# Softmax denominators formed once per pixel column, inverted in 64 columns and spread by a selection matmul

**Trace summary.** One profiled execution on the slowest core, in us unless ns is written; L12 is line 12 of the kernel. 1 busy time (PEld: TensorE's weight loads), 2 busy tenths in 40 slices (PEclk: granted clock), 3 DMA queues, 4 the chain that ended last, 5 costly groups with the idle time before them and its releaser, 6 DMA issues.

```text
span 708.2 us, 25262 instructions
## 1 busy us (share of the span) xinstructions
PE 495.6 (70%) x11378; PEld 281.7 (40%) x11378; DVE 480.2 (68%) x613; ACT 272.3 (38%) x432; POOL 237.7 (34%) x352
## 2 busy tenths in 40 slices
PE   0032595879569894689569894689578886799780
PEld 0030253435335452345335452345335543455440
DVE  2869638774885769494875769495858678734772
ACT  0680057224633184224633184125533174225220
POOL 2365008500761029300761038300852048302200
PEclk9999798999878997999878997899879997999995
DMA  6007307420585007820585008820584015511605
GB/s 135 1 0 163 80 8 144 101 57 5 116 186 121 4 21 176 176 55 4 111 184 129 3 20 187 172 48 5 127 187 111 4 34 124 125 26 26 145 15 118
DMA packets 28074, 61.19 MB, mean 86 GB/s; under 512 B 10912, under 2 KB 15168, under 8 KB 25920
## 3 DMA queue, kind: packets, MB, share of 16 engines
q1 hardware_dynamic: 23536, 57.29, 37.2%
q0 software_dynamic: 4096, 2.11, 1.7%
q10 hardware_dynamic: 336, 0.19, 0.1%
HBM read 17.08 MB, written 16.78 MB: 48 GB/s over the span
## 4 chain that ended last, share of the span: by engine, by line
PE 39%; DMA 17%; DVE 13%; issue 11%; SPq 9%; ACT 5%; POOL 2%; ACTq 0%; DVEq 0%; POOLq 0%
PE scores L1058 13%; PE scores L1080 13%; DMA quer<-q_temp 9%; DMA out<-x_all 5%; PE bank L1058 5%; DVE x_all L922 4%; SPq L461 3%; PE group L1093 3%; SPq L470 2%; POOL staged L373 2%; PE group L1097 2%; PE bank L1016 2%; DMA x_all<-in_x 2%; DMA highs<-in_L_conv_w_dwconv 1%; SPq L450 1%
## 5 line engine op out<-in xcount | busy, mean ns | idle before, releaser
L1080 PE MATMUL scores<-quer,keys 128*64 128x256 f32 x1024 | 145.1, 432 | 45.5 <-DMA quer<-q_temp 34.3
L1058 PE MATMUL scores<-stack,w_conv 64*32 64x512 f16 x4608 | 140.6, 395 | 0.0
L373 POOL TENSOR_TENSOR staged<-low_low,staged 128x256 f16<-128x256 f32 x32 | 28.3, 883 | 296.1 <-ACT staged L574 295.9
L657 ACT ACTIVATE probs<-scores 128x1024 f32<-128x1024 f32 x64 | 65.4, 1022 | 160.3 <-PE scores L1080 160.3
L1080 PEld LDWEIGHTS scores<-quer,keys 128*64 128x64 f32 x1024 | 77.5, 153 | 109.8 <-issue 47.2
L956 DVE RECIPROCAL inv_sum<-group 128x256 f32<-128x256 f32 x32 | 56.2, 1757 | 80.7 <-PE group L1097 80.7
L1058 PEld LDWEIGHTS scores<-stack,w_conv 64*32 64x32 f16 x4608 | 66.8, 95 | 71.9 <-issue 23.2
L373 POOL TENSOR_TENSOR staged<-sums,staged 128x256 f16<-128x256 f32 x64 | 75.0, 1191 | 0.0
L1058 PE MATMUL bank<-stack,w_conv 64*32 64x512 f16 (+1 forms) x2736 | 68.5, 346 | 0.5 <-issue 0.5
L426 POOL DMA_DIRECT2D quer<-q_temp x128 | 67.4, 531 | 0.0
L1058 PEld LDWEIGHTS bank<-stack,w_conv 64*32 64x32 f16 x2736 | 59.4, 92 | 13.7 <-issue 7.8
(11 more groups left out here) (122 smaller groups left out, 708.1 us busy)
## 6 DMA issues: line engine op xcount, KB each, us to landing
stack<-staged SPq DMA_DIRECT2D x96, 132.0 KB
x_all<-in_x SPq DMA_DIRECT2D x24, 512.0 KB, 7.3
out<-x_all SPq DMA_DIRECT2D x24, 512.0 KB, 6.5
keys<-q_unit SPq DMA_DIRECT2D x64, 64.0 KB
stack<-staged SPq DMA_DIRECT2D x32, 99.0 KB
x_all<-in_x SPq DMA_DIRECT2D x8, 384.0 KB, 10.8
out<-x_all SPq DMA_DIRECT2D x8, 384.0 KB, 8.1
quer<-q_temp SPq DMA_DIRECT2D x128, 16.0 KB
```

The costliest lines, as they stand in the source:

```text
L373: last = pool.tensor_tensor(low[:, band], whole, high[:, band], ALU.subtract)
L657: nc.scalar.activation(probs[:, u % 2], scores[u % 2][:, :, :, :], ACT.Exp).then_inc(exped, 1)
L1058: last = nc.tensor.matmul(bank[BANK_OF[name]][C * t:C * t + C, at:at + HW * rows], w_conv[2 * C * half:2 * C * half + 2 * C, split, pair, ...
L1080: last = nc.tensor.matmul(scores[s][N * y:N * y + N, w], keys_win[:, slot, 2 * w + y], quer_win[:, slot, :, 2 * w + y], start=True, stop=True)
```

**Starting point.**

| what | before |
|---|---|
| median of three runs | 713.84 us |
| profiled execution | 710.07 us, span 708.2 us |
| mean granted TensorE clock | 0.904 |
| TensorE (PE) busy | 495.6 us, 70% |
| VectorE (DVE) busy | 480.2 us, 68% |
| ScalarE (ACT) busy | 272.3 us, 38% |
| sums by the ones (L1097), 512 instructions | 41.3 us |
| weighing of values (L1093), 2048 instructions | 44.5 us |
| reciprocal (L956), 32 of 128x256 | 56.2 us, 1757 ns each |
| ScalarE copies from PSUM (L665, L666) | 556 ns for 480 columns, 192 ns for 32 |
| chain that ended last, by engine | PE 39%, DMA 17%, DVE 13% |

**Task.**

```python
ll, lh, hl, hh = _dwt_haar(group_norm(x))            # x: (8, 32, 128, 128) f32
filt = relu(conv1x1(relu(conv3x3([lh, hl], w_high1, groups=2)), w_high2))
v_inp = depthwise3x3(conv1x1(ll, w_qkv))[:, 2 * C:]
v = v_inp * filt + v_inp
q = windows(roll(ll, -4)).reshape(Bw, HEADS, hd, N)   # 8x8 windows: N = 64; HEADS = 4, hd = 8
qn = q / maximum(norm(q, axis=-2), 1e-12)
attn = (einsum('bhdn,bhdm->bhnm', qn, qn) + bias) * temperature
attn = softmax(attn, axis=-1)
out = conv1x1(roll(unwindow(einsum('bhdm,bhnm->bhdn', vv, attn)), 4), w_proj)
yh = relu(conv3x3([lh, hl, hh], w_highout, groups=3))
x = x + _idwt_haar(out, *split(yh))
```

**Modification.** The ones block is replaced by selection columns: unit's window pair and row half pick one PSUM row for each sum, so that all sums of a group lie in 128 partitions by 64 columns, each twice. `weigh` runs 16 matmuls of 64 columns for them instead of 4 of 256. ScalarE copies these 64 columns to SBUF and copies the 256 columns of weighted values unnormalised into `att`. VectorE floors and inverts 64 columns. Four matmuls of a 128x128 selection matrix (`place_sums`) spread the inverses over channels and windows in PSUM, and VectorE multiplies `att` by them. The spreading of group g stands on TensorE behind the weighing of unit 2g + 2, that of an image's last group behind the next image's sums of squares. ScalarE's copies for a group stand between two exponentials, and those of the last group ahead of the next image's squaring. The part of `merge_high` for the next group stands between VectorE's inverting and its multiplication.

```diff
+            def gather_group(img, g):          # ScalarE
+                act.wait_ge(weighted, UNITS * img.i + (2 * g + 2))
+                need(act, z_inverted, GROUPS * img.i + g)
+                nc.scalar.activation(z_sum[:, :], group[g % 2][:, 1, 0, :], ACT.Copy).then_inc(z_taken, 1)
+                nc.scalar.activation(att_group(g), group[g % 2][:, 0, :, :].rearrange("p w (r c) -> p w r c", c=WS),
+                                     ACT.Copy).then_inc(gathered, 1)
...
-                for u in range(UNITS):
-                    exp_unit(img, u)
+                exp_unit(img, 0)
+                exp_unit(img, 1)
+                for g in range(GROUPS - 1):
+                    exp_unit(img, 2 * g + 2)
+                    gather_group(img, g)
+                    exp_unit(img, 2 * g + 3)
+                gather_group(img, GROUPS - 1)
                 if nxt is not None:
                     wait_loads(act, img)
                     square(nxt)
...
+            def invert_sums(img, g):           # VectorE
+                n = GROUPS * img.i + g
+                dve.wait_ge(z_taken, n + 1)
+                nc.vector.tensor_scalar(z_raised[:, :], z_sum[:, :], Z_FLOOR, None, ALU.max).then_inc(att_step, 1)
                 dve.wait_ge(att_step, n + 1)
+                nc.vector.reciprocal(z_inv[:, :], z_raised[:, :]).then_inc(z_inverted, 1)
...
+            def normalise_group(img, g):
+                n = GROUPS * img.i + g
+                dve.wait_ge(z_placed, n + 1)
+                dve.wait_ge(gathered, n + 1)
+                dst = att_group(g)
+                nc.vector.tensor_tensor(dst, dst, group[g % 2][:, 1, :, :].rearrange("p w (r c) -> p w r c", c=WS),
                                         ALU.mult).then_inc(attended, 1)
...
+                merge_high(img, 0)
                 for g in range(GROUPS):
-                    merge_high(img, g)
-                    normalise_group(img, prev, g)
+                    invert_sums(img, g)
+                    if g + 1 < GROUPS:
+                        merge_high(img, g + 1)
+                    normalise_group(img, g)
...
-                for h in range(HEADS):         # TensorE, weigh
-                    last = nc.tensor.matmul(group[g % 2][32 * h:32 * h + 32, 1], z_ones[:, s, :], probs[:, s, :, h, :],
-                                            start=False, stop=(s == 1), skip_group_check=True)
+                for w in range(HC):
+                    for h in range(HEADS):
+                        last = nc.tensor.matmul(group[g % 2][32 * h:32 * h + 32, 1, 0, :], z_ones[:, s, w, :],
+                                                probs[:, s, w, h, :], start=False, stop=(s == 1 and w == HC - 1),
+                                                skip_group_check=True)
...
+            def place_sums(img, g):
+                pe.wait_ge(z_inverted, GROUPS * img.i + (g + 1))
+                pe.wait_ge(gathered, GROUPS * img.i + (g + 1))
+                for w in range(HC):
+                    last = nc.tensor.matmul(group[g % 2][:, 1, w, :], z_spread[:, w, :], z_inv[:, :],
+                                            start=(w == 0), stop=True, skip_group_check=True)
+                last.then_inc(z_placed, 1)
...
                 square_sums(img, 0)
                 square_sums(img, 1)
+                if prev is not None:
+                    place_sums(prev, GROUPS - 1)
...
                     weigh(img, u)
+                    if u >= 2 and u % 2 == 0:
+                        place_sums(img, u // 2 - 1)
```

More of the change, by code:

```diff
@@ L65 @@
 W_FLOOR = 1e-30
+Z_FLOOR = 1e-36
+Z_ROWS = 4 * HC
 BANK_OF = {"ss_0": 0, "ss_1": 1, "v_0": 2, "hh_0": 3, "mean": 6, "h1_0": 4, "h1_1": 5, "v_1": 0, "hh_1": 1, "var": 7,
@@ L144, in build @@
         probs = sb("probs", [P, 2, HC, HEADS, N])
-        inv_sum = sb("inv_sum", [P, HC * N])
+        z_sum = sb("z_sum", [P, N])
+        z_raised = sb("z_raised", [P, N])
+        z_inv = sb("z_inv", [P, N])
         att = sb("att", [P, QPIX])
@@ L165, in build @@
         h_ones = sb("h_ones", [P, P])
-        z_ones = sb("z_ones", [P, 2, 32])
+        z_ones = sb("z_ones", [P, 2, HC, 32])
+        z_spread = sb("z_spread", [P, HC, P])
         w_conv = sb("w_conv", [P, 2, CONVS // 2, TAPS, C], F16)
@@ L243, in build @@
         gated = sem("gated")
+        gathered = sem("gathered")
+        z_taken = sem("z_taken")
+        z_inverted = sem("z_inverted")
+        z_placed = sem("z_placed")
         attended = sem("attended")
@@ L349, in taps, with att_group @@
             return stack[2 * C * half:2 * C * half + 2 * C, slot, at:at + rows * PITCH].rearrange("p (r c) -> p r c", c=PITCH)[:, :, 0:HW]
+        def att_group(g):
+            pair, half = g // 2, g % 2
+            dst = att[:, HALF * pair:HALF * pair + HALF].rearrange("p (r w c) -> p w r c", w=WC, c=WS)
+            return dst[:, HC * half:HC * half + HC]
         block = ctx.enter_context(nc.Block())
@@ L406, in _ @@
                                     base=HD - 1, pattern=[[HD, P // HD], [0, HD]], channel_multiplier=-1))
[L407 to L411, removed]
-            low_parts(FIRST)
+            then(pool.memset(z_ones[:, :, :, :], 0.0))
+            z_flat = z_ones[:, :, :, :].rearrange("p s w r -> p (s w r)")
+            for y in range(2):
+                for twice in range(2):
+                    at = y + Z_ROWS * twice
+                    then(pool.memset(z_flat[N * y:N * y + N, at:at + 7 * 34 + 1:34], 1.0))
+            low_parts(FIRST)
+            then(pool.memset(z_spread[:, :, :], 0.0))
+            for w in range(HC):
+                spread_view = z_spread[:, w, :].rearrange("p (h s y d) -> p h s y d", h=HEADS, s=2, y=2)
+                then(pool.affine_select(out=spread_view, in_=spread_view, compare_op=ALU.not_equal, fill=1.0,
+                                        base=-2 * w, pattern=[[-32, HEADS], [-8, 2], [-1, 2], [0, HD]],
+                                        channel_multiplier=1))
             then(pool.memset(quer[:, :, :, :], 0.0))
@@ L946, in place_values @@
                 last.then_inc(evicted[b], 1)
-            def normalise_group(img, prev, g):
+            def invert_sums(img, g):
                 n = GROUPS * img.i + g
[L950 to L957, removed]
-                dve.wait_ge(att_step, n + 1)
[L959 to L963, removed]
+                dve.wait_ge(z_taken, n + 1)
+                nc.vector.tensor_scalar(z_raised[:, :], z_sum[:, :], Z_FLOOR, None, ALU.max).then_inc(att_step, 1)
+                dve.wait_ge(att_step, n + 1)
+                nc.vector.reciprocal(z_inv[:, :], z_raised[:, :]).then_inc(z_inverted, 1)
[5 more added lines that the diff above has]
+                nc.vector.tensor_tensor(dst, dst, group[g % 2][:, 1, :, :].rearrange("p w (r c) -> p w r c", c=WS),
                                         ALU.mult).then_inc(attended, 1)
@@ L1095, in weigh @@
                                          skip_group_check=True)
-                for h in range(HEADS):
-                    last = nc.tensor.matmul(group[g % 2][32 * h:32 * h + 32, 1], z_ones[:, s, :], probs[:, s, :, h, :],
-                                            start=False, stop=(s == 1), skip_group_check=True)
-                last.then_inc(weighted, 1)
+                for w in range(HC):
[3 more added lines that the diff above has]
+                                                skip_group_check=True)
+                last.then_inc(weighted, 1)
+            def place_sums(img, g):
+                pe.wait_ge(z_inverted, GROUPS * img.i + (g + 1))
+                pe.wait_ge(gathered, GROUPS * img.i + (g + 1))
+                for w in range(HC):
+                    last = nc.tensor.matmul(group[g % 2][:, 1, w, :], z_spread[:, w, :], z_inv[:, :],
+                                            start=(w == 0), stop=True, skip_group_check=True)
+                last.then_inc(z_placed, 1)
             def project(img, holder, y):
@@ L1180, in step_image @@
                     weigh(img, u)
+                    if u >= 2 and u % 2 == 0:
+                        place_sums(img, u // 2 - 1)
             over_images(step_image)
+            place_sums(LAST, GROUPS - 1)
             for y in range(2):
@@ L1187 @@
 EARLY_STEPS = 2 + 3 + 1 + NQ + 2
-POOL_STEPS = EARLY_STEPS + 3 + 3 + 1 + 4 + 3
+POOL_STEPS = EARLY_STEPS + 3 + 3 + 1 + 4 + 3 + 1 + HC
 W_STEPS = 6
```

**Effect.** Slower: a run takes 5.2% more time than it did.

The changed kernel takes 749.41 us (median of 4 runs, 748.96 to 750.85) against 713.94 us before (711.92 to 714.45): ratio 1.0515, 95% interval 1.0481 to 1.0549.

The account below looks back on a forecast made before the run. Attention was taken as TensorE-bound once unit 3's queries landed. Split sums and spreadings gave 31 us over eight images, borders 20 us: 51 us, less some 6 us for waits, so 758 us, range 738 to 772 us.

Parts of the forecast that it names:

- The spreading inside the attention: TensorE in the attention: each spreading costs about 1.0 us with its matmuls; three make 3.0 us an image.
- The border: Image's end: squaring waits for the last weighing and two copies; norms' floor 2.8 us later, 20 us on seven borders.
- the price of the two copies: ScalarE at an image's end: both copies take about 0.75 us, estimated from those of 32 and 480 columns.
- The split sums: TensorE in the attention: 0.58 us instead of 0.43 us, 0.15 us for each of six units, 0.9 us an image.
- What it removes lies off this path: VectorE: reciprocal falls from 1.76 to perhaps 0.5 us, but has slack; only an image's last one precedes the floor.
- The waits that take a part back: Whole kernel: waits absorb a part of the added work, some 6 us taken off the 51 us sum.
- the attention run on TensorE without a gap: Attention: after unit 3's queries land, the chain runs through TensorE's scores, weighing and sums to the image's end.

**Why the prediction was right, and where its terms were off.**

**Main cause.** The kernel became 35.5 us slower (713.94 to 749.41 us) because the sums' inverses are spread by TensorE matmuls on the engine that bounds the attention, and because the copies, the spreading and the multiplication of an image's last group were put ahead of work that the next image waits for. With both taken away, the border's order put back and the three spreadings inside the attention left out, the kernel took 709.37 us, 5.4 us below the kernel before on the same chip (714.79), though it keeps the split sums, ScalarE's copies and the last group's spreading: these cost no more together than the shorter work of VectorE gives back. With the border's order alone put back it took 732.37 us. So, in that order, the border is 17.0 us and the spreadings are 23.0 us. In the other order, with the three spreadings alone left out, it took 734.98 us: the spreadings are then 14.4 us and the border 25.6. Each of these two middle times is the median of four runs, 726.01 to 734.68 and 733.13 to 739.34 us, so that the split between the parts is less sure than their sum of 40.0 us.

**The spreading inside the attention: right.** The forecast was about 1.0 us each, from eight loads of a full 128x128, which took 0.86 us for transposes in the kernel before, all on TensorE's path once the queries of unit 3 have landed. A unit with a spreading took 3.94 us and one without 2.91. The eight loads took 0.97 us in the attention, and seven of them 0.86 us at the border, 121 to 123 ns each, while the matmuls between them have only 64 columns. The Trainium skill, "TensorE: Matmul & The Clock Gate", section "LDWEIGHTS (loading the stationary operand)", says that the time of a weight load goes by its columns and not by its rows, and gives columns divided by 1.2 in ns; an estimate from that is 107 ns for 128 columns. The trace agrees with it within some 15%: 108 ns a load for those transposes, 121 to 123 ns here. Leaving the three spreadings out of each of eight images gave 23.0 us back with the border's order put back (24 forecast), and 14.4 us with the changed order.

**The border: right in kind, somewhat smaller.** The forecast was that squaring waits for the last weighing and two copies, and that the norms' floor would start 5.3 us behind the last sums where it had been 2.5 us. It started 4.76 us behind (413.65 - 408.89). What was off is first the price of the two copies: 0.75 us had been taken, where a line through the two copies named for it (0.19 us for 32 columns, 0.56 us for 480) gives 0.59 us for both. ScalarE was done with both 0.57 us after the last sums (0.22 and 0.38 us, overlapping by 0.10), and squaring began 0.45 us after them. The rest is overlap: the spreading began 1.82 us after the start of the sums of squares (1.98 taken), and the floor 0.34 us after the start of the multiplication (0.42 taken). In the traces the way from the last sums to TensorE's mean grew from 9.11 to 11.36 us, 2.25 us where 2.8 were forecast, or 16 us on seven borders where 20 were.

**The split sums: wrong.** The forecast took 0.58 us for 16 matmuls of 64 columns against 0.43 us for 4 of 256, 0.15 us a unit and some 7 us in all. A unit took 2.91 us with the split and 2.90 us without. The 0.58 us was a piece of the chain that ended last: it runs to the end of the values' last matmul (385.95 us), though the sums' matmuls had been streaming since 385.77, and so a part of it belonged to them. From start to start the values held TensorE for 0.47 us. The sums, from their start to that of the next scores, held it for 0.56 us after the change (403.85 - 403.29) against 0.55 before (383.43 - 382.88). Split in the kernel before with nothing else changed, they made 718.03 us against 714.79, ratio 1.0048 (1.0018 to 1.0078). These 3 us are not in the unit's time, and what they are stays open.

**"What it removes lies off this path": true of the changed kernel, through its own order.** The forecast granted that an image's last reciprocal stands ahead of the norms' floor, and saw no gain in it. With the border's order put back there is one: the floor started 1.17 us after the sums of squares began, where before the change it had started 2.58 us after, and the mean came 8.54 us behind the last sums instead of 9.11: 0.57 us an image of gain, from the shorter work of VectorE and the floor's place ahead of the multiplication, that the changed kernel's order covers up. It goes the same way as the 709.37 us with the three spreadings left out as well, below the kernel before.

**The waits that take a part back** had been put at 6 us without a row for it. The predicted sum of 51 us less the split sums (7 us) and the border's excess (4 us) leaves 40 us, and 35.5 were measured: so a rest of about 4.5 us was taken back. That the 6 us came near it is luck. No run isolated the waits, but the traces show where TensorE idles less: before the attention's scores, values and sums it idled 50.4 us before the change and 45.9 us after. The forecast had the attention run on TensorE without a gap once the queries of unit 3 have landed, and this step was wrong in two places. In the first and the seventh image TensorE waits for the queries of the last two units as well, 4.67 and 4.77 us before the change and 2.35 and 3.56 us after, with two spreadings now ahead of these waits. And at the end of an image's attention ScalarE's last exponential (1.03 us) stands in the chain ahead of the last weighing, a wait into which the third spreading falls: it cost 0.87 us and not 1.03. These are single executions, 748.96 and 710.07 us, which differ by 38.9 us where the medians differ by 35.5. Another such place is the last image, where TensorE waited 1.84 us for a unit's queries before and not at all after, with a gap of 1.17 us in its stead; from its transposes (657.67 and 694.61) to the end of the span it grew by 2.0 us, though its attention has three spreadings of 1.03 us. In all, 758 us was forecast with 738 to 772, and 749.41 came.

**What to carry to other kernels.**

Work taken from an engine with slack is no gain when the engine that bounds the stage has to do the spreading: count what a full weight load per matmul costs there before shortening an operation elsewhere. Take a matmul's price from start to start in the timeline, not from its piece in a chain, which includes the tail that the next one overlaps. At the end of a pipeline's stage, look at which short operation of the next stage (here a squaring of 1.06 us) was running under the last matmuls, and don't put new work ahead of it.

**What the runs showed of the hardware that had not been expected.**

Four times the matmul instructions at a quarter of the columns, in 32-column tiles of the array, ran at the same rate: 32 instructions in 0.56 us against 8 in 0.55 us, although the weight loads' busy time in a unit went from 0.19 to 0.52 us. They ran beside the matmuls.

TensorE stops in mid-stream, where no wait of the program stands. In the middle of a unit's value matmuls of the kernel after:

```profile
468.38 0.41 PE L1130 MATMUL group<-probs,values 128*32 128x64 f32 x10
...
472.41 0.76 PE L1130 MATMUL group<-probs,values 128*32 128x64 f32 x19 [3.62 <-issue]
```

Such gaps of 3.6 to 5.5 us stand in four images of the kernel after, close to where unit 3 otherwise waits for its queries, and one of 4.15 us stands in the kernel before. The queue that brings instructions moved 104 packets after and 89 before. In each of these five gaps one of its 16 KB packets was moving, and TensorE went on 1.4 to 1.5 us after it ended: here the packet moved from 469.52 to 470.89 us, and the matmuls went on at 472.41. That a stretch of instructions comes late fits this, and no run tested it. In three of these images (the fourth to the sixth) the way from the second unit's first value matmul to unit 3's scores took 5.7 to 6.6 us after and 5.3 to 6.6 us before, so there the gap takes the place of that wait.

The same convolution of 144 matmuls ran 4.16 us behind a border in one image and 5.82 us in another of the same execution of the changed kernel; the granted clock was 1.00 (2.4 GHz) over the first and 0.71 over the second, a part of it at 1.2 GHz. The Trainium skill, "TensorE: Matmul & The Clock Gate", section "What's actually happening", tells of a gate that passes half or all of the pulses by how busy the engine has been; the mean of 0.71 over 5.82 us, against 1.00 over 4.16 us for the same matmuls, agrees with two rates within one stretch.
